# A state-space block and expert FFN on one core: the step orders of all five engines rewritten, two accumulation-bank pools, and the state sums on VectorE

## What was changed

Five things are done. The state sums leave GpSimd: VectorE sums a class of more than two states with one reduction into a new tile `ysum`, and smaller ones by additions. Up projections rotate over three banks (2, 3, 4) rather than four, and a product may run two ahead of the SiLU that empties its bank. Attention products, `delta` and `states` alternate between banks 1 and 5 in the order of a list `OUTS`. `delta`, `states` and the up projections are interleaved in TensorE's list, and the lists of the other four engines are written anew, with the SiLU steps of ScalarE split around smaller pieces. ScalarE's list has ten table swaps in each direction where there were five. The large fill of `gt` and the multiplications by A (`times_A`, the groups of `fs<-tsu,aval`) stand elsewhere in GpSimd's list, and `f_rows` has a semaphore for each of three slots.

```diff
+        OUTS = [("attn", 0), ..., ("attn", 4), ("delta", 0), ("delta", 1),
+                ("states", 0), ("states", 1), ("attn", 5), ("attn", 6), ("attn", 7)]
+        def out_bank(kind, u):
+            return (1, 5)[OUTS.index((kind, u)) % 2]
# up(): TensorE
-                    past(pe, f_silu, j - 3)
-                    pe.matmul(bank[0:m, 2 + j % 4, :], ...
+                    past(pe, f_silu, j - 2)
+                    pe.matmul(bank[0:m, 2 + j % 3, :], ...
# GpSimd
-            norm2(5)
-            for c, (_, _, w) in enumerate(CLASSES):
-                ... memset(flat(fa, c)[:, 0::w], 0.0)
-            for c in (3, 4):
-                times_A(fs, ...)
-            with_bias(6)
-            with_bias(7)
-            softplus(2)
-            weight_C(0)
-            for c in SCANS[1:]:
-                weight_C(c)
-                sum_class(c)
-            pool.sem_inc(t_yall, 1)
+            many_weights(3)
+            softplus(1)
+            restart(0)
+            with_bias(6)
+            many_decays()
+            restart(1) ... restart(4)
+            norm2(5)
+            with_bias(7)
+            many_weights(4)
+            weight_C(0)
+            softplus(2)
+            weight_C(3)
+            weight_C(1)
+            weight_C(2)
+            weight_C(4)
# VectorE
+            def sum_class(c):
+                dve.wait_ge(t_yc, SCANS.index(c) + 1)
+                if ns > 2:
+                    dve.tensor_reduce(ysum[:, :, 0:w], v.rearrange("p n b w -> p b w n"), AX.X, ALU.add)
+                    add(yT[:, :, TAIL - w:TAIL], yT[:, :, TAIL - w:TAIL], ysum[:, :, 0:w])
+                else:
+                    for n in range(ns):
+                        add(yT[:, :, TAIL - w:TAIL], yT[:, :, TAIL - w:TAIL], v[:, n])
...
             scan(0)
+            raise_flag()
             scan(3)
+            residual2(1)
+            weigh(0)
             scan(1)
             choose(2)
-            gate(2, *range(NB))
-            weigh(0)
             weigh(3)
             weigh(1)
+            scan(2)
+            scan(4)
+            gate(2, 0, 1)
             settle(2)
-            residual2(2)
-            scan(2)
-            weigh(2)
-            scan(4)
-            weigh(4)
-            gate(3, *range(NB))
+            gate(2, 2)
+            weigh(2)
+            sum_class(3)
+            gate(2, 3)
+            gate(3, 0, 1)
+            weigh(4)
+            gate(3, 2, 3)
+            sum_class(2)
+            sum_class(1)
+            sum_class(4)
             own()
+            residual2(2)
             residual1(6)
# TensorE, the stretch of delta and states
-            turn_tail(0)
-            turn_tail(1)
-            up(1, 3, 4)
-            delta(0)
-            delta(1)
-            states(0)
-            states(1)
+            up(1, 4)
+            turn_tail(0)
+            delta(0)
+            turn_tail(1)
+            up(2, 0)
+            delta(1)
+            states(0)
+            up(2, 1)
+            states(1)
+            attn_out(5)
```

More of the change, by code:

```diff
@@ L125, in build @@
         rows = sb("rows", [2 * N, B, TAIL])
+        ysum = sb("ysum", [P, B, max(w for _, ns, w in CLASSES if ns > 2)])
         gprod = sb("gprod", [P, len(CLASSES), B])
@@ L227, in build @@
         f_wide = [[sem(f"f_wide{h}_{k}") for k in range(NB)] for h in range(2)]
-        f_rows = sems("f_rows0 f_rows1")
+        f_rows = [sem(f"f_rows{s}") for s in range(SLOTS)]
         waited = sem("waited")
@@ L364, in _ @@
             states_to_rows()
-            for c in range(len(CLASSES)):
-                spread_B(c)
+            spread_B(4)
+            spread_B(0)
+            spread_B(3)
+            spread_B(1)
+            spread_B(2)
+            gate_rows(1)
+            spread_C(3)
+            spread_C(0)
+            widen(2)
             store(0)
-            gate_rows(1)
-            widen(2)
+            spread_C(1)
             store(1)
+            spread_C(2)
             widen(3)
-            for c in SCANS:
-                spread_C(c)
+            spread_C(4)
+            gate_rows(2)
             store(2)
-            gate_rows(2)
             widen(4)
+            widen(5)
             store(3)
-            widen(5)
             gate_rows(3)
+            widen(6)
             store(4)
-            widen(6)
+            widen(7)
             store(5)
-            widen(7)
             store(6)
@@ L450, in softplus, with weight_C, restart, step_times_x @@
                 pool.tensor_tensor(lsp[:, :, :], lgq[:, :, :], lgd[:, :, :], ALU.add).then_inc(r_sp, 1)
+            def weight_C(c):
+                pool.wait_ge(t_zc, SCANS.index(c) + 1)
+                pool.wait_ge(C_in[c], 16 * CLASSES[c][1])
+                pool.tensor_tensor(flat(fv, c), flat(fv, c), flat(fa, c), ALU.mult).then_inc(t_yc, 1)
+            def restart(c):
+                pool.wait_ge(t_a, c + 1)
+                pool.memset(flat(fa, c)[:, 0::CLASSES[c][2]], 0.0).then_inc(t_a0, 1)
+            def step_times_x():
+                pool.wait_ge(turn_read, turn_no("tail", 1))
+                pool.wait_ge(t_dl, 2)
+                pool.tensor_tensor(tw[:, :, :], tdl[:, :, 0:TAIL],
+                                   per_seq(txT[:, :, :].rearrange("p t q -> p (t q)")), ALU.mult).then_inc(t_w, 1)
+            def many_decays():
+                pool.wait_ge(t_dl, 2)
+                pool.wait_ge(aval_c, 1)
+                times_A(fa, tdl[:, :, TAIL - CLASSES[4][2]:TAIL], 4, t_pa)
+            def many_weights(c):
+                pool.wait_ge(s_o, UA)
+                pool.wait_ge(t_su, 2)
+                pool.wait_ge(aval_c, 1)
+                times_A(fs, tsu[:, :, SEG - CLASSES[c][2]:SEG], c, t_ps)
+            def ramps():
+                for e in range(E):
+                    pool.memset(ramp[:, e:e + 1], float(E - e)).then_inc(ramp_c, 1)
+            def masks():
+                pool.memset(mask[:, :], 1.0).then_inc(zeroed, 1)
+            def masks_cut():
+                pool.wait_ge(zeroed, 2)
+                pool.memset(mask[:, TAIL::SEG], 0.0).then_inc(consts, 1)
+            def state_weights():
+                pool.wait_ge(ld_attn, 16)
+                pool.tensor_scalar(wstate[:, 0:N], wx[:, R:R + N], 0.5, None, ALU.mult).then_inc(wstate_c, 1)
+                pool.tensor_copy(wstate[:, N:2 * N], wx[:, R + N:R + 2 * N]).then_inc(wstate_c, 1)
             pool.memset(ident[:, :], 0.0).then_inc(zeroed, 1)
@@ L461, in _ @@
             pool.memset(logh[:, :], 0.5 * LOG_TINY).then_inc(consts, 1)
+            pool.wait_ge(ident_c, 1)
+            pool.wait_ge(average_c, 1)
+            pool.wait_ge(consts, 3)
+            pool.wait_ge(norm_c, 2)
+            pool.memset(gt[H:H + 32, :, NB, :], 1.0).then_inc(ones_c, 1)
+            pool.wait_ge(ones_c, 1)
             pool.wait_ge(ld_first, 16)
-            pool.wait_ge(norm_c, 2)
+            masks()
             with_bias(0)
+            ramps()
             norm1(0)
+            norm1(1)
@@ L466, in _ @@
             with_bias(1)
-            norm1(1)
-            for e in range(E):
-                pool.memset(ramp[:, e:e + 1], float(E - e)).then_inc(ramp_c, 1)
+            with_bias(2)
             norm2(0)
-            pool.memset(mask[:, :], 1.0).then_inc(zeroed, 1)
+            with_bias(3)
+            norm1(2)
             norm2(1)
[L473 to L476, removed]
@@ L511, in _ @@
-            with_bias(6)
+            restart(0)
+            with_bias(6)
+            many_decays()
+            restart(1)
+            restart(2)
+            restart(3)
+            restart(4)
+            norm2(5)
             with_bias(7)
+            many_weights(4)
+            weight_C(0)
             softplus(2)
[L515 to L521, removed]
@@ L568, in _, with combined @@
             act.preload_act_table_set("silu_and_others")
+            def combined():
+                act.wait_ge(wcomb_p, 1)
+                act.copy(wcomb[:, :], bank[:, 3, 0:P]).then_inc(wcomb_c, 1)
             def turn_out(kind, u, dst, src):
@@ L642, in size @@
                 act.wait_ge(t_z, k + 1)
-                act.activation(half_of(tab, k).rearrange("p b w -> p (b w)"), bank[:, 1, :], ACT.Abs,
+                act.activation(half_of(tab, k).rearrange("p b w -> p (b w)"), bank[:, out_bank("delta", k), :], ACT.Abs,
                                bias=bdt[:, :]).then_inc(t_ab, 1)
@@ L653, in states_out @@
                 act.wait_ge(t_bcp, k + 1)
-                act.copy(half_of(rows, k).rearrange("n b w -> n (b w)"), bank[0:2 * N, 1, :]).then_inc(t_bc, 1)
+                act.copy(half_of(rows, k).rearrange("n b w -> n (b w)"), bank[0:2 * N, out_bank("states", k), :]).then_inc(t_bc, 1)
             def per_state(c, dst, src, func, scales, many_scale, many, multiplied, ready, **bias):
@@ L673, in weight @@
                 w = CLASSES[c][2]
+                if c == 0:
+                    act.wait_ge(t_su, 2)
+                    act.wait_ge(s_o, UA)
```

(194 more changed lines are left out.)

205 lines of the change are left out of this document (95 added, 110 removed).

## What the kernel has to compute

```python
# x: (4, 1024, 128);  d = 128, 16 states, 8 experts, the best 2 of them, h = 64
def selective_scan(u, delta, A, B, C, D):
    dA = einsum('bld,dn->bldn', delta, A)
    dB_u = einsum('bld,bld,bln->bldn', delta, u, B)
    dA_shift = concatenate([dA[:, 1:], zeros_like(dA[:, :1])], axis=1)
    dA_cumsum = exp(flip(cumsum(flip(dA_shift, 1), 1), 1))
    xs = cumsum(dB_u * dA_cumsum, axis=1) / (dA_cumsum + 1e-12)
    return einsum('bldn,bln->bld', xs, C) + u * D

n = layernorm(x)
x_dbl = n @ W_x                                   # 64 columns of delta, 16 of B, 16 of C
delta = softplus(x_dbl[..., :64] @ W_dt + b_dt)
x = x + selective_scan(n, delta, -exp(A_log), B, C, D) @ W_out + b_out

X = layernorm(x)
activation = sqrt(softplus(X @ routing_W.T + expert_bias))
combine = one_hot of top_k(activation, 2), each times its value, summed
x = x + (silu(X @ sW1 + sb1) @ sW2 + sb2) \
      + sum_e combine[e] * (silu(X @ rW1[e] + rb1[e]) @ rW2[e] + rb2[e])
```

## Where the time went without the edit

| | before |
|---|---|
| median of 3 runs | 223.25 us |
| profiled execution, its own time | 223.08 us |
| span of its profile | 221.2 us |
| mean granted clock of TensorE | 0.753 of full speed |
| TensorE matmul busy | 135.3 us (61%) |
| VectorE busy | 111.1 us (50%) |
| ScalarE busy | 78.2 us (35%) |
| GpSimd busy | 81.5 us (37%) |

### Profiler output for the unedited kernel

The page is one execution under the profiler, slowest core; times in us unless marked ns, Lnnn a source line. Parts: engine busy times, 40 slices in busy tenths (PEclk is TensorE's granted clock), DMA queues, the critical chain, the costliest instruction groups (busy, mean ns, idle before and its releaser), DMA issues.

```text
span 221.2 us, 2130 instructions
## 1 busy us (share of the span) xinstructions
PE 135.3 (61%) x589; PEld 93.3 (42%) x589; DVE 111.1 (50%) x298; ACT 78.2 (35%) x144; POOL 81.5 (37%) x113
## 2 busy tenths in 40 slices
PE   1849917547692989701795039800097399894972
PEld 0736403111450984600643039200097257383961
DVE  1792294020039509981259999997136250506050
ACT  2044754743334016924247930600003336530000
POOL 3777066000007350016239938999711202000000
PEclk9976975855569599965587556975569769997699
DMA  6960002640593001000366640024402400046411
GB/s 202 368 255 0 0 0 53 188 152 7 164 173 96 0 0 47 5 0 0 112 202 218 108 85 0 7 78 135 133 3 67 175 0 3 1 132 205 152 50 56
DMA packets 17698, 20.09 MB, mean 91 GB/s; under 512 B 2672, under 2 KB 10672, under 8 KB 17680
## 3 DMA queue, kind: packets, MB, share of 16 engines
q1 hardware_dynamic: 17168, 19.33, 29.5%
q10 hardware_dynamic: 512, 0.56, 1.0%
HBM read 17.40 MB, written 2.47 MB: 90 GB/s over the span
## 4 chain that ended last, share of the span: by engine, by line
PE 37%; POOL 21%; DVE 17%; ACT 8%; issue 7%; DMA 4%; SPq 3%; DVEq 0%; POOLq 0%; ACTq 0%
PE bank L888 13%; PE bank L873 10%; POOL fv L527 6%; POOL fv L519 5%; PE bank L862 4%; POOL fs L431 4%; PE bank L790 3%; DVE gt L1195 3%; PE bank L827 3%; DMA xa<-in_x 2%; DVE st L1025 2%; ACT xn L593 2%; DVE ra L1065 2%; SPq L320 2%; POOL rs L406 2%
## 5 line engine op out<-in xcount | busy, mean ns | idle before, releaser
L888 PE MATMUL bank<-w,gt 128*128 128x128 f32 (+1 forms) x320 | 48.0, 317 | 18.8 <-DVE gt L1195 16.9
L888 PEld LDWEIGHTS bank<-w,gt 128*128 128x128 f32 (+1 forms) x320 | 45.6, 228 | 23.7 <-issue 19.1
L873 PE MATMUL bank<-xT,centred 128*128 128x512 f32 (+1 forms) x80 | 45.0, 696 | 1.0 <-ACT gt L602 1.0
L602 ACT ACTIVATE gt<-bank,ffn 128x512 f32<-128x512 f32 (+1 forms) x40 | 26.8, 686 | 36.8 <-PE bank L873 36.8
L404 POOL TENSOR_TENSOR rs<-mv,epsv 128x4 f32<-128x4 f32 x14 | 3.5, 251 | 75.9 <-DVE mv L1029 72.6
L1195 DVE TENSOR_TENSOR gt<-gt,gwide 128x512 f32<-128x512 f32 x32 | 25.5, 851 | 1.3 <-DMA gwide<-gates_row 1.2
L1065 DVE SCALAR_TENSOR_TENSOR ra<-bank,rs,ra 128x128 f32<-128x128 f32 x24 | 6.7, 343 | 36.2 <-PE bank L827 36.2
L873 PEld LDWEIGHTS bank<-xT,centred 128*128 128x128 f32 (+1 forms) x80 | 15.5, 217 | 18.7 <-issue 11.5
L593 ACT ACTIVATE xn<-ra,rs 128x128 f32<-128x128 f32 x32 | 10.2, 390 | 36.0 <-POOL rs L406 36.0
L1200 DVE TENSOR_TENSOR yo<-ra,bank 128x512 f32<-128x512 f32 x7 | 4.8, 684 | 23.7 <-PE bank L888 23.7
L862 PE MATMUL bank<-centred,xT 128*128 128x8 f32 x64 | 12.4, 323 | 6.9 <-ACT xT L573 6.9
(11 more groups left out here) (108 smaller groups left out, 159.3 us busy)
## 6 DMA issues: line engine op xcount, KB each, us to landing
gwide<-gates_row SPq DMA_DIRECT2D x64, 128.0 KB, 2.9
xa<-in_x SPq DMA_DIRECT2D x8, 256.0 KB, 6.1
out<-yo SPq DMA_DIRECT2D x16, 128.0 KB, 2.2
fs<-in_xT SPq DMA_DIRECT2D x6, 256.0 KB, 6.4
fv<-states_row SPq DMA_DIRECT2D x9, 64.0 KB, 5.5
fa<-states_row SPq DMA_DIRECT2D x9, 64.0 KB, 2.7
fv<-states_row SPq DMA_DIRECT2D x1, 512.0 KB, 3.9
fv<-states_row SPq DMA_DIRECT2D x2, 256.0 KB, 5.4
```

The lines of the kernel that those rows point to most:

```text
L602: act.activation(gt[0:n, v % SLOTS, k, :], bank[0:n, 2 + j % 4, :], ACT.Silu, bias=b1[0:n, k:k + 1]).then_inc(f_silu, 1)
L873: pe.matmul(bank[0:m, 2 + j % 4, :], w1[:, P * k:P * k + m], xT2[:, v % FEATS, :], start=True, stop=True).then_inc(f_up, 1)
L888: mm = pe.matmul(bank[:, down_bank(v, t), P * t:P * t + P], gt[0:n, v % SLOTS, k, P * t:P * t + P], w2[0:n, k, :], start=(k == order[0]), ...
```

## On the chip

Change in run time: -25.8%.

The kernel after takes 165.59 us (median of 4 runs, 164.77 to 166.65) against 223.68 us before: a ratio of 0.7415, 95% interval 0.734 to 0.749. The 58.1 us gained are almost four times the 15 us of the prediction's sum. The profiled execution took 164.79 us, its span is 162.9 us. Some executions of a kernel are a little slower than the rest, so every time of a kernel is the median of all executions and every ratio is taken from the fast ones.

A forecast was written before the change was run, and what follows sets the result against it. No engine being full, it took waits between the engines' lists to bound the kernel. Its terms, 8 + 6 + 4 - 3 = 15 us of 223, leaned a little further for TensorE's hole, gave 205 us, range 191 to 219.

The forecast's parts named there:

- 6 us won: Products by A (7.75 us before the weighting) split, one moved ahead of the scans, scans freed from a late clearing step: 6 us.
- one hole of 17.7 us: TensorE's wait for `own` in one piece, 17.7 us, named as where time can be won.
- 4 us won: `delta` and `states` in alternating banks no longer stand still 3.7 us on one bank's emptying, and more follows: 4 us.
- 1 us lost for three up banks: Up projections on three banks were counted as a loss of 1 us.
- 8 us won: 11.6 us of sums leave GpSimd, cost some 4.5 us on VectorE, partly hidden behind the weighting: 8 us won.
- the 11 predicted: Sums on VectorE and new banks together: 8 + 4 - 1 us.
- About 60 us ... that the change hardly shortens: Turning, up and down products behind TensorE's hole: about 60 us, which the change would hardly shorten.
- 2 us lost: Ten more ScalarE table loads of 1.28 us, 12.8 us in all, counted as 2 us lost since ScalarE is over half idle.
- The rival case: Rigid lists, 12.8 us of loads and 4.5 us of VectorE sums outweigh 11.6 us off GpSimd: about 229 us; slower: 0.08.

## Review

### Why the prediction was wrong

The prediction was faster, 205 us, in a range of 191 to 219; the kernel took 165.6 against 223.7 before. The direction held, the size did not.

- **The main cause of the gain is the order of the five lists.** The chain from the step sizes through scans and weights to the direct term no longer stands behind the units' work. With only that whole chain moved ahead in all five lists of the kernel before (called the coarse move below), and nothing else of the change, the kernel took 200.6 us instead of 223.2 (22.6 us). With all the new orders and the sums on VectorE, but with the old banks, it took 182.3 us (41.4 us of the 58.1). With the sums and the banks of the change but the old orders it took 214.2 us, so 48.6 us came only with the new orders.
- **The step that failed:** "6 us won", the term for the steps that move ahead, where all the new orders together gave the 48.6 us above. It priced the moved steps by their own length inside the chain between 115.5 and 160.6 us (the two products by A, 7.75 us) and took the start of that stretch as given. That start was itself set by the lists: the first scan began at 115.4 us and now begins at 71.8, though the five scans' own time fell only from 13.3 to 11.2 us. In the kernel before, the step sizes were ready at 69.5 us, 46 us ahead of the first scan, and VectorE had waited 15.5 us in one piece for an attention product ahead of them. The prediction spoke of one hole of 17.7 us as where time can be won; VectorE was idle for 110 of 221 us (span less busy time) and TensorE for 86, and in the kernel after they were idle for 46 and 44.
- **Banks, "4 us won" and 1 us lost for three up banks.** The mechanism was right and the size was off: with attention back in its old banks and three up banks kept, the kernel took 180.4 us, so the alternating pair of attention banks gives 14.8 us. A fourth up bank changed nothing measurable (182.3 us, intervals overlap). In the old bank TensorE waited 4.86 us for a residual before unit 4's product, in its in-order list ahead of `delta`, and the step sizes came 13 us later. Which of the pair's products needs the second bank was not run separately.
- **Sums on VectorE, "8 us won" for 4.5 us of VectorE.** They take 6.3 us there, since each of the two reductions over the states takes 1.94 us. The 1.03 us read for a 1024-column product was itself the mean of four such products of 1.22 us and one of 128 columns, so even a product of that size takes more. Put back on GpSimd alone, they cost 3.3 us. Under the old orders sums and banks together gave 9.9 us, close to the 11 predicted. The sum of these terms held in the kernel that they were read from, though no run there parts them, and it did not carry over to the new orders.
- **"About 60 us ... that the change hardly shortens"** behind the direct term: wrong by 11.8 us (60.6 to 48.8). With the coarse move it stayed at 60.0 us, with the new orders and old banks it was 53.2. In TensorE's two lists up projections of unit 6 now stand between the turnings of units 6 and 7, and the second attention product is not behind 20 down products. For the same 261 matmuls behind the direct term TensorE was busy 39.6 us instead of 45.7, at a mean granted clock of 0.94 against 0.86, which is about half of the 11.8. No run undid this part alone.
- **Table loads, "2 us lost".** Twenty loads of 1.28 us in place of ten. The chain of waits after has 3.4% + 3.2% of 162.9 us, 10.8 us, on the two lines of loads; before, three of them (3.7 us) are among the chain's pieces. So 2 us was probably too little, but no run isolated it. The rival case, in which the loads and VectorE's sums outweigh what GpSimd is spared and the kernel slows to 229 us, did not come about.
- **The clock** was in no term of the sum, and it rose. These are the window views of the kernel before and of the kernel after, with the same columns (stretch, its length, then busy us of PE, PEld, DVE, ACT and POOL, the granted clock, DMA share and GB/s):

```profile
0.00:60.00 60.00, 37.01 (x106) 19.82 (x107) 22.24 (x112) 26.68 (x50) 21.23 (x53) 0.73 0.39 124
...
115.00:160.00 45.00, 16.15 (x67) 11.30 (x65) 38.04 (x34) 15.94 (x27) 38.90 (x31) 0.66 0.37 99
```

```profile
0.00:60.00 60.00, 46.17 (x214) 27.78 (x215) 45.07 (x185) 44.09 (x77) 34.11 (x66) 1.00 0.46 143
60.00:115.00 55.00, 33.88 (x123) 21.21 (x122) 50.64 (x67) 28.14 (x48) 31.74 (x27) 0.66 0.40 100
```

In the first 60 us TensorE did twice as many matmuls (214 against 106), at a granted clock of 1.00 (the level of 2.4 GHz), where the kernel before had a mean of 0.73 of that between its two levels. In the stretch where TensorE stands longest behind the other engines the mean is 0.66 in both kernels. Four matmuls of up projections that took 3.76 us at 59.1 us in the kernel before took 1.88 us at 28.8 us in the kernel after. It is not the cause of the whole: the coarse move gained 22.6 us at a mean clock of 0.768, against 0.753 before, with TensorE busy 136.7 us against 135.3. All these kernels show the same 589 matmuls, so the fall of TensorE's busy time, to 127.2 us with the new orders and old banks and to 118.8 in the kernel after, gives the clock's direct share as an estimate: 16.5 of the 58.3 us between the spans. The clock rose here because of the edits, as nothing else differs between these kernels; what shorter matmuls brought on the other engines was not separated. The Trainium skill ("TensorE: Matmul & The Clock Gate", section "What's actually happening") describes a gate that holds the array at half rate by default and is released by activity; by that description, more work in the first 60 us gives a higher clock, and the trace agrees, 1.00 against 0.73.

What stays open: the fine interleaving and the coarse move were never run with the same banks and sums. From 200.6 us (coarse move, old banks, sums on GpSimd) to 182.3 us (all new orders, old banks, sums on VectorE) there are 18 us, of which the sums account for about 3; the remaining 15 is a difference of runs, not a run. It does not lie ahead of the first scan, which began 9 us earlier with the coarse move (76.0 against 85.0 us), but between that scan and the direct term (63.0 against 42.3 us) and in the tail (60.0 against 53.2). "The orders" also stand here for the rest of the change, which no run isolates: the new order of the DMA queue, the semaphore for each of three slots, and the wait of `residual1` for its own result, which moved to `stats2`.

### What to carry to other kernels

Where every engine runs a fixed list and none is near full (61% at most here), follow the longest dependent chain link by link and ask for each link when its inputs were ready and which step of its list it stood behind; look for the gain in that gap (46 us before the first scan here, of which the change took 23), not in the length of the steps that move. Move every link: here, with deltas, decays and scans ahead and one buffer still held by a late product the first scan came 27 us sooner and the kernel gained 2.7 us (224.1 to 221.4, about 1%), with all of them 22.6. Give a bank of its own to a product that others of the chain wait behind, and measure it under the order that will be used: here it was worth 14.8 us under the new orders, while under the old ones banks and sums together gave 9.9.

### What the runs showed of the hardware

VectorE's products of 128x512 took longer while GpSimd multiplied. In the kernel after a gating product took 2.87 us beside GpSimd's products by C, and 0.69 us where GpSimd was idle (first the two rows of the crowded stretch from GpSimd's and VectorE's timelines, then the quiet one):

```profile
94.70 4.66 POOL L464 TENSOR_TENSOR fv<-fv,fa 128x1024 f32<-128x1024 f32 x2
...
97.04 2.87 DVE L1330 TENSOR_TENSOR gt<-gt,gwide 128x512 f32<-128x512 f32 x1
...
121.88 0.69 DVE L1330 TENSOR_TENSOR gt<-gt,gwide 128x512 f32<-128x512 f32 x1 [0.89 <-DMA gwide<-gates_row]
```

The Trainium skill ("SBUF — State Buffer", section "Who interferes with whom") says that a VectorE instruction with two SBUF inputs contends with a GpSimd instruction that reads SBUF, and calls the port pair that they share an exclusive lock. The trace agrees: 2.87 us is 0.69 plus 2.2, about one of GpSimd's products of 2.33.

A table swap cost its load and no more where ScalarE had work at once:

```profile
47.72 0.63 ACT L671 ACTIVATE tab<-fa 128x512 f32<-128x512 f32 x1
48.37 1.28 ACT L652 ACT_TABLE_LOAD   x1
49.66 0.69 ACT L623 ACTIVATE gt<-bank,ffn 128x512 f32<-128x512 f32 x1
```

The Trainium skill ("ScalarE: Activation LUTs", section "What ACT_TABLE_LOAD costs") gives 1283 ns for the load, which the trace has to the nanosecond, and about 1380 ns more for draining, 2.66 us in all. Here the SiLU starts 1.31 us after the step before the load ended (48.35 to 49.66); the measurement decides, and by it this swap cost half of what the page gives.

A reduction over the states, read with a stride, took 1.94 us for 1024 columns, against 1.22 us for a VectorE product of 1024 columns in the kernel before. The second of the two took 1.93 us with GpSimd idle, so it is not GpSimd that stretched it. No run reads the same states without the stride.
